# A Mamba and expert layer: convolution with channels on partitions, B and C taps off TensorE, earlier weight loads and routing

## What was changed

Three things are joined. (1) The token convolution is turned: it gives channels on partitions and positions along the free axis, in 5 split products (15 fast matmuls) instead of 20 full-precision matmuls; x is split in a high part by ScalarE and a low part by VectorE, the result is copied by ScalarE and turned back by four transposes. (2) B and C are projected once (3 matmuls instead of 12); their four taps are applied behind it, the last by ScalarE, three by VectorE. x and z change places in the order of the projections. (3) The second expert layers are loaded behind the last projection, the first layers in two parts, and the last unit is routed in its own step; GpSimd's last scatters are reordered. Tiles are laid out anew for this, and the table gets a third entry for each block, the place of the second layer.

```diff
-    ROUTE_AT = [g[-1] + 4 for g in GROUPS]
+    ROUTE_AT = [g[-1] + 4 for g in GROUPS[:-1]]
...
-        splits = [(w_in, [v[:, :] for v in w_in2]), (w_tap, [v[:, :, :] for v in w_tap2])]
+        splits = [(tokw, [v[:, :, :] for v in tokw2]), (w_in, [v[:, :] for v in w_in2]), (w_tap, [v[:, :, :] for v in w_tap2])]
...
-        chunks = (("z", 0, 3), ("x", 0, 2), ("x", 1, 2), ("z", 1, 3), ("bc", 2, 3))
+        chunks = (("x", 0, 2), ("x", 1, 2), ("z", 0, 3), ("z", 1, 3))
...
+                def first_layers(e0, e1):
+                    sp.dma_start(w1v[:, e0:e1, 0:DH], ew1[e0:e1].rearrange("e d h -> d e h")).then_inc(S.wload, 16)
+                    sp.dma_start(w1v[:, e0:e1, DH + NF:EW], rows(eb2[e0:e1].rearrange("e f -> (e f)"), 128)
+                                 .rearrange("p o (e f) -> p (o e) f", f=F)).then_inc(S.wload, 16)
+
+                sp.wait_ge(S.ip_ready, 4 * UNITS)
+                sp.wait_ge(S.pd_ready, UNITS)
+                sp.dma_start(w2.rearrange("p (n d) -> p n d", d=F),
+                             ew2.rearrange("e h d -> (e h) d").rearrange("(n p) d -> p n d", p=128))\
+                    .then_inc(S.wload, 16)
+                sp.wait_ge(S.yg_ready, 2 * UNITS - 2)
+                first_layers(LATE, E)
                 sp.wait_ge(S.po_used, UNITS)
...
+                first_layers(0, LATE)
...
-                    for j in range(4):
-                        t0 = LIN * (j // 2) + CH * (j % 2)
-                        for k in range(5):
-                            p = 128 if k < 4 else 64
-                            last = nc.tensor.matmul(psum[0:CH, 1, j * F:(j + 1) * F],
-                                                    xT[0:p, t0 + 2 * k:t0 + 2 * k + CH], tokw[0:p, k, :],
-                                                    start=(k == 0), stop=(k == 4))
+                    for k in range(5):
+                        last = product(psum[:, 1, 0:UT], [v[:, k, :] for v in tokw2],
+                                       [v[:, :, 2 * k:2 * k + L] for v in xT2], k == 0, k == 4)
+                    last.then_inc(S.convT_psum, 1)
+
+                def conv_rows(a):
+                    pe.wait_ge(S.cT_ready, a + 1)
+                    for j in range(4):
+                        last = nc.tensor.transpose(psum[0:CH, 1, j * F:(j + 1) * F], cT[:, j * CH:(j + 1) * CH],
+                                                   ident[:, :])
                     last.then_inc(S.conv_done, 1)
...
+                def bc_projection(b):
+                    later(pe, S.ip_used, 4 * b)
+                    product(psum[:, 3, 0:UT], [v[:, 512:640] for v in w_in2],
+                            [v[:, :, PADL:] for v in hnT2[b % 2]], True, True).then_inc(S.bc_psum, 1)
...
                     if c is not None: scores(c, 0); decays(c, 0)
-                    if b is not None: dt_projection(b, t); projection(b, 0, None)
+                    if b is not None: dt_projection(b, t); bc_projection(b)
                     if a is not None: x_transposes(a)
-                    if b is not None: projection(b, 1, d)
+                    if b is not None: projection(b, 0, d)
                     if a is not None: conv(a, b)
                     if d is not None: hh_transposes(d, a, t)
-                    if c is not None: mix(c, 0); scores(c, 1); decays(c, 1)
+                    if c is not None: mix(c, 0)
+                    if a is not None: conv_rows(a)
+                    if c is not None: scores(c, 1); decays(c, 1)
                     if m is not None: ranks(m, d)
                     if d is not None: logits(d)
-                    if b is not None: projection(b, 2, None); projection(b, 3, None); x_rows(b)
+                    if b is not None: projection(b, 1, None); projection(b, 2, None); x_rows(b)
                     if d is not None: shared_up(d, b)
+                    if d == UNITS - 1: ranks(len(GROUPS) - 1, d)
                     if c is not None: mix(c, 1)
-                    if b is not None: projection(b, 4, d)
+                    if b is not None: projection(b, 3, d)
                     if c is not None: output(c)
...
+                    nc.scalar.activation(xT2[0][:, :, :], psum[:, 0, :].rearrange("p (b t) -> p b t", b=2),
+                                         ACT.Copy).then_inc(S.x_hi_ready, 1)
...
+                    nc.scalar.activation(cT, psum[:, 1, 0:UT], ACT.Copy).then_inc(S.cT_ready, 1)
...
+                def bc_begin(b):
+                    act.wait_ge(S.bc_psum, b + 1)
+                    later(act, S.bct_ready, b)
+                    nc.scalar.activation(bc_sum.rearrange("p b t -> p (b t)"), psum[:, 3, 0:UT], ACT.Identity,
+                                         scale=cw_bc[:, KC - 1:KC], bias=cb[:, 2:3]).then_inc(S.bc_begun, 1)
+
+                def bc_silu(b):
+                    act.wait_ge(S.bc_used, b + 1)
+                    i = bc_sum.rearrange("p b t -> p (b t)")
+                    nc.scalar.activation(BT[b % 2], i[0:64, :], ACT.Silu)
+                    nc.scalar.activation(CT[b % 2], i[64:128, :], ACT.Silu).then_inc(S.bct_ready, 1)
...
-                    if b is not None: silu(b, 0)
+                    if b is not None: bc_begin(b)
                     if a is not None: x_copy(a)
-                    if b is not None: silu(b, 1)
+                    if b is not None: silu(b, 0)
                     if d is not None: stage(d)
-                    if a is not None: tanh(a)
+                    if b is not None: bc_silu(b)
+                    if a is not None: convT_copy(a)
                     if d is not None: hhT_copy(d)
-                    if a is not None: relu(a)
+                    if a is not None: tanh(a); relu(a)
...
-                    if c is not None: gate(c, 1); rr_of(c); rs8_of(c)
-                    if u is not None: scatter(u, (0, 1))
+                    if c is not None: gate(c, 1)
+                    if c == UNITS - 1: scatter(UNITS - 4, (0, 1))
+                    if c is not None: rr_of(c)
+                    if c == UNITS - 1: scatter(UNITS - 4, (2,))
+                    if c is not None: rs8_of(c)
+                    if u is not None and u < UNITS - 5: scatter(u, (0, 1))
+                    if u == UNITS - 5: scatter(u, range(4))
+                scatter(UNITS - 4, (3,))
+                for u in range(UNITS - 3, UNITS):
+                    scatter(u, range(4))
...
+                def x_rest(a):
+                    dve.wait_ge(S.x_hi_ready, a + 1)
+                    V.tensor_tensor(xT2[1][:, :, :], psum[:, 0, :].rearrange("p (b t) -> p b t", b=2),
+                                    xT2[0][:, :, :].bitcast(fp32), ALU.subtract).then_inc(S.xT_ready, 1)
...
+                def bc_taps(b):
+                    dve.wait_ge(S.bc_begun, b + 1)
+                    u = psum[:, 3, 0:UT].rearrange("p (b t) -> p b t", b=2)
+                    for back in range(1, KC):
+                        o = bc_sum[:, :, back:]
+                        last = V.scalar_tensor_tensor(o, u[:, :, 0:L - back], cw_bc[:, KC - 1 - back:KC - back], o,
+                                                      ALU.mult, ALU.add)
+                        if back < KC - 1:
+                            own(last)
+                    last.then_inc(S.bc_used, 1)
...
                     if c is not None: scans(c, 0)
                     if b is not None: dt_first(b)
+                    if a is not None: x_rest(a)
                     if c is not None: decayed_scores(c, 0)
+                    if b is not None: bc_taps(b)
                     if d is not None: normed(d)
                     if m is not None: choose(m)
                     if b is not None: dt_rest(b)
...
+                    if d == UNITS - 1: choose(len(GROUPS) - 1); slots(len(GROUPS) - 1)
                     if c is not None: skip_add(c, 1)
```

More of the change, by code:

```diff
@@ L138, in audio_tower @@
         cb = sb("cb", [128, 3])
+        cw_bc = sb("cw_bc", [128, KC])
         dtb = sb("dtb", [CH, NH])
@@ L187, in audio_tower @@
         LG = sb("LG", [CH, NCH * E])
-        ARENA = 31770
+        ARENA = 31552
         arena_at = nc.sbuf_base
@@ L226, in audio_tower @@
         pos[0] = 0
-        weights_at = 12800
+        diag2 = take(CH, 2, L)
+        w_out = take(128, 2, F)
+        persist_end = pos[0]
         x_all = take(128, 2 * SEQS, CIN)
@@ L237, in audio_tower @@
         w_in = take(F, 644)
-        w_tap = take(F, KC, 384)
+        w_tap = take(F, KC, 256)
+        tokw = take(128, 5, F)
         iota_i = take(128, E).bitcast(i32)
@@ L241, in audio_tower @@
         iota_b = take(128, 2).bitcast(i32)
[L242 to L255, removed]
+        setup_end = pos[0]
+        pos[0] = persist_end
         L0 = take(CH, NH, L)
@@ L262, in audio_tower @@
         Sq = take(128, 2, UT)
+        Xd = take(CH, 4, DI)
+        dt = [take(CH, 4 * NH) for _ in range(2)]
+        dec = [take(CH, 4, NH) for _ in range(2)]
         st = take(CH, 4, 6)
@@ L275, in audio_tower @@
         s2 = take(CH, 16)
```

(68 more changed lines are left out.)

50 lines of the change are left out of this document (26 added, 24 removed).

## The program it belongs to

```python
# token convolution: K = 9, 64 -> 128 channels
wnorm = jnp.sqrt(jnp.maximum(wsq, 0.0))                    # window norms of x
scale = jnp.where(wnorm < 1.0, 1.0, 1.0 / (wnorm + EPS))[..., None]
v = conv(x, kernel) * scale
y = relu(tanh(|v|) * sign(v) + bias)
# Mamba2: 4 heads of 64, state 64
zxbcdt = layernorm(y) @ in_proj_w                          # z 256, x 256, B 64, C 64, dt 4
xBC = silu(causal depthwise conv of 4 taps(xBC) + conv_b)
h_t = decay_t * h_{t-1} + dt_t * x_t B_t ;  y_t = h_t . C_t
y = (y + D * x) * silu(z);  y = rms_norm(y) * norm_w;  h = h + y @ out_proj_w
# experts: 16 of 128 -> 512 -> 128, two per token, beside a shared one, then a feed-forward
h = layer_norm(layernorm(h)); vals, idx = top_k(softmax((h @ router_w + router_b) / 0.7), 2)
moe = sum of the two chosen experts' outputs + 0.25 * shared(h)
out = x + moe + ff(layer_norm(moe))
```

## Baseline

| | before |
|---|---|
| time of the profiled execution | 1127.81 us |
| its span | 1126.0 us |
| TensorE matmuls (PE) busy | 970.0 us, 86% |
| weight loads (PEld) | 818.4 us, 73% |
| VectorE (DVE) | 740.7 us, 66% |
| ScalarE (ACT) | 432.2 us, 38% |
| GpSimd (POOL) | 568.9 us, 51% |
| mean DMA rate | 52 GB/s |

### Its profile

The page is one execution under the profiler, slowest core; times in us unless marked ns, Lnnn a source line. Parts: engine busy times, 40 slices in busy tenths (PEclk is TensorE's granted clock), DMA queues, the critical chain, the costliest instruction groups (busy, mean ns, idle before and its releaser), DMA issues. The chain is left out here.

```text
span 1126.0 us, 23313 instructions
## 1 busy us (share of the span) xinstructions
PE 970.0 (86%) x6705; PEld 818.4 (73%) x6706; DVE 740.7 (66%) x2269; ACT 432.2 (38%) x1051; POOL 568.9 (51%) x531
## 2 busy tenths in 40 slices
PE   0599999999999999999876249999999999398887
PEld 0477888888788888878755139989989999266665
DVE  4247778788797878878765415555555555388884
ACT  3122333333333333333221125555555555144443
POOL 3034444566676566677553725555555555243343
PEclk9899999999999999999976659999999999699999
DMA  6400000000000000000002922222222221223331
GB/s 132 103 20 2 9 10 11 26 22 21 17 29 29 28 20 22 17 19 20 19 17 112 298 62 67 56 61 59 58 61 63 60 63 48 71 57 81 93 97 37
DMA packets 76303, 59.02 MB, mean 52 GB/s; under 512 B 19200, under 2 KB 67643, under 8 KB 76112
## 3 DMA queue, kind: packets, MB, share of 16 engines
q1 hardware_dynamic: 67696, 41.88, 14.4%
q0 software_dynamic: 8544, 16.34, 4.4%
HBM read 35.62 MB, written 23.81 MB: 53 GB/s over the span
## 5 line engine op out<-in xcount | busy, mean ns | idle before, releaser
L1378 POOL DMA_INDIRECT y_tokens<-arena x139 | 153.6, 1105 | 155.9 <-DVE arena L1401 129.6
L1365 ACT ACTIVATE arena<-psum,arena 128x128 f32<-128x128 f32 x556 | 158.6, 369 | 140.4 <-PE psum L1339 140.4
L1339 PE MATMUL psum<-arena 128*128 128x128 f32 x1112 | 155.1, 283 | 12.7 <-DVE arena L1393 9.7
L1339 PEld LDWEIGHTS psum<-arena 128*128 128x128 f32 x1112 | 136.5, 193 | 25.4 <-DVE arena L1393 12.8
L1352 PE MATMUL psum<-arena 128*128 x1112 | 147.8, 276 | 0.4 <-ACT arena L1365 0.4
L1008 POOL DMA_INDIRECT x_slots<-arena,idx x128 | 127.4, 995 | 36.0 <-issue 33.6
L1393 DVE COPY arena<-arena 128x644 f32 x139 | 72.4, 521 | 107.8 <-DVE arena L1401 69.9
L1352 PEld LDWEIGHTS psum<-arena 128*128 128x128 f32 x1112 | 136.0, 193 | 0.6 <-issue 0.6
L623 PE MATMUL psum<-arena 128*124 128x128 f32 (+1 forms) x640 | 98.4, 298 | 0.7 <-ACT arena L852 0.7
L623 PEld LDWEIGHTS psum<-arena 128*124 128x124 f32 (+1 forms) x640 | 83.6, 193 | 16.7 <-issue 1.8
L603 PE MATMUL psum<-hnT_hi,w_tap_hi 128*128 128x496 f32 x192 | 79.6, 415 | 0.0
(11 more groups left out here) (237 smaller groups left out, 1965.9 us busy)
## 6 DMA issues: line engine op xcount, KB each, us to landing
arena<-x_slots SPq DMA_DIRECT2D x139, 64.5 KB
arena<-y_tokens SPq DMA_DIRECT2D x16, 448.0 KB
arena<-in_x SPq DMA_DIRECT2D x16, 256.0 KB, 2.8
arena<-in_ew SPq DMA_DIRECT2D x1, 4096.0 KB, 14.7
arena<-in_ew SPq DMA_DIRECT2D x16, 256.0 KB, 5.3
out_tokens<-arena SPq DMA_DIRECT2D x16, 224.0 KB
y_tokens<-arena POOLq DMA_INDIRECT x139
x_slots<-zero_src SPq DMA_DIRECT2D x33, 64.5 KB, 3.5
```

Source lines behind the costliest of these rows:

```text
L1339: last = nc.tensor.matmul(psum[:, 2 + b.q % 2, k * 128:(k + 1) * 128], w1_blk[b.q % 4][:, k * 128:(k + 1) * 128], hT[b.q % 2], start=True, ...
L1365: last = nc.scalar.activation(EHT[t.q % 2][:, k * 128:(k + 1) * 128], psum[:, 2 + t.q % 2, k * 128:(k + 1) * 128], ACT.Silu, bias=w1_blk[t ...
L1378: nc.gpsimd.indirect_dma_start(out=y_tokens, out_offset=bass.IndirectOffsetOnAxis(ap=xb[t.q][:, F:F + 1].bitcast(i32), axis=0), in_=YO[t.q ...
```

## Forecast, written ahead of the run

TensorE was taken to bound the long first stage, with VectorE becoming the limit from the fifth step. Sum: 1128 - 8 (first steps) - 8 (stage's end) = 1112, 1 back for pipeline fills: 1113 us, range 1094 to 1132.

## On the chip

The kernel now needs 1.5% more time.

After the change the median is 1144.56 us (ten runs, 1137.19 to 1149.16), against 1127.24 us for the kernel before (ten runs, 1124.51 to 1128.27). The ratio after to before is 1.0148, 95% interval 1.012 to 1.0176. Three of the ten runs lie at 1137 to 1138 us with a mean granted clock of 0.943, the others at 1144 to 1149 with 0.932 to 0.937; what decides between them is open, and even the fastest is slower than the slowest run of before.

What follows compares the result with a forecast made beforehand.

Steps and rivals of the forecast that it cites:

- The price of the steps with routing: From the fifth step on, VectorE becomes the limit: steps with routing 1 to 2 us longer, those without slightly shorter.
- The four first steps at 2 us each, -8: In the first steps VectorE has room (106.24 of 155.00 us), so perhaps four steps give 2 us each: -8.
- The -8 at the stage's end: Six of the 32 last GpSimd scatters move ahead, 7.6 us, and earlier weight loads cease to matter: -8 us.
- The 1 us for longer fills of the pipeline: In the pipeline of the first stage, longer fills give 1 us back, from 1112 to 1113 us.
- 4.1 us a step off TensorE: Each pipeline step: TensorE loses 2.0 us by the turned convolution and 2.1 by B/C, nearly nothing gained from step five.
- The way to slower that I named: VectorE's longer chain makes ten or so middle steps 2 us longer, +20, TensorE's clock falls: 1135 us; slower had chance 0.19.
- my own sum for VectorE: Per pipeline step, VectorE's 27.3 us of 34 become 30, plus about 2.7 us waiting for the norm's round trip.

## Review

### Why the prediction was wrong

The forecast was 1113 us, faster; measured were 1144.56 us against 1127.24, slower by 1.5%. **The main cause is VectorE's three passes for the B and C taps, 2.2 us a step: without them and the waits for them, with all else of the change in place, the kernel took 1115.9 us, 28.7 us less.** With B and C projected with their taps on TensorE again, and the turned convolution kept, it took 1109.2 us. With the old convolution and the taps on VectorE it took 1145.4.

**The price of the steps with routing is the term that failed.** I had said that VectorE would become the limit from the fifth step on, that steps with routing would be 1 to 2 us longer and the others slightly shorter, in all nearly nothing. For the steps with routing the mechanism was right and the size wrong: they got 3.4 to 6.3 us longer (six of them, 29.2 us together), the others stayed at 33.6. I had counted only VectorE's added work, measured at 2.8 us, less its slack, 1.2 us in the trace of before. Two terms were missing:

- The added work slides VectorE's dt polynomial onto GpSimd's bias addition. One operation of 0.17 us with both inputs in SBUF then lasts 1.88 us, until the addition ends, in five of six steps. With that addition made to wait for the polynomial, none of these operations lasted over 0.18 us, and three steps of six took 37.1 to 37.2 us instead of 38.5 to 39.9; the kernel took 1141.3 us, which is within the spread of the change's runs. The Trainium skill, "SBUF — State Buffer", section "Who interferes with whom", says that a VectorE instruction with two SBUF inputs contends with a GpSimd instruction that reads SBUF, and that the lock is exclusive. The trace agrees with the contention; by the recorded starts, which are rough for GpSimd, the operation began 0.54 us ahead of the addition and was held all the same. In the kernel before, the same addition ran beside VectorE's skip and scans, which read one input from PSUM and kept their length. Only in the fifth step did it meet the polynomial: there an operation of 0.17 us took 1.24.
- TensorE's pause ahead of x's rows, 3.15 us (2.35 in the first such step), is followed by a low clock: in the 3.4 us behind it the granted clock was 0.50 to 0.63, and the stretch from x's rows to the second mix took 4.0 to 5.2 instead of 2.7 us, another 1.3 to 2.5 us in each of the six steps.

In the step from 318.0 to 356.3 us this adds up: 2.8 + 1.7 - 1.2 + 1.3 = 4.6 us, and it was 4.7 us longer than the like step of before.

For the steps without routing the reason was wrong too. VectorE was not their limit: with its three passes left out they kept their 33.6 us as well.

**The four first steps at 2 us each, -8, did not come either.** I argued from VectorE's average of 106 of 155 us. They took 3.2 us more (124.9 against 121.7). With the turned convolution and B and C as before they took 115.9, and with the old convolution as well 121.0, so the convolution did save 5.1 us here (and gave it back elsewhere: 1.3 us in the setup and first step, 2.3 in the steps with routing, 1.8 in the others). With the taps merely left out they took 122.6: of the 9 us that the B/C part costs in these steps, VectorE's passes are 2.3, and 6.7 come with the rest of it, its order, ScalarE's pass and their waits, which no run told apart. An average does not show room: what counts is what stands ahead of the operation for which TensorE waits.

**The -8 at the stage's end was right, for the reason given.** From GpSimd's last power in the pipeline to its last scatter the time fell from 42.1 to 34.9 us, -7.3, with 26 scatters behind that power instead of 32. Not foreseen was another -7.3 us in the expert stage, which the diff touches only by where the second layers lie and the third table entry. With this part alone the kernel took 1109.7 us. So the part that I priced at -8 is worth -17; of the two that were to lighten TensorE the convolution is worth 0 (1109.2 against 1109.7) and the B/C part +35. The 1 us for longer fills of the pipeline was small too: behind the last step the way to the last power took 3.9 us more.

**Why the lighter TensorE brought nothing in the steps without routing.** The forecast took 4.1 us a step off TensorE; its busy time in such a step fell from 32.9 to 29.8 us, and the step stayed at 33.6. Before, and with the stage's end alone changed, TensorE waits only 0.6 us in it, for ScalarE ahead of x's rows. With the convolution turned and B/C as before, TensorE reached the router's transposes 2.0 us earlier and gave it all back in a wait of 2.1 us at the same place. That place is tied to GpSimd, whose queue (power, scatters, exponential, scatters, bias) runs unbroken up to the first gate. The bias and the gate in one step of the kernel before, and then with the convolution turned and B/C as before:

```profile
326.12 1.32 POOL L955 TENSOR_TENSOR arena<-arena,tokb 124x512 f32<-124x512 f32 x1
327.36 1.29 POOL L985 TENSOR_TENSOR arena<-arena 128x496 f32<-128x496 f32 x1
```

```profile
288.30 1.31 POOL L992 TENSOR_TENSOR arena<-arena,tokb 124x512 f32<-124x512 f32 x1
289.55 1.25 POOL L1022 TENSOR_TENSOR arena<-arena 128x496 f32<-128x496 f32 x1
```

From step 7 on the gate starts 19.4 to 19.5 us behind the norm's transposes before the change, with the stage's end alone, with the turned convolution and B/C of before, and with the taps left out. Two limits of nearly the same length stood one behind the other, and the page, which names TensorE busy for 98% of the stretch and GpSimd for 63%, shows only the first. GpSimd's 63% is an average: the queue up to the gate has no pause, and the pauses lie behind the gates, where it can't work ahead. With half of the scatters moved out of the queue the gate came 1.3 us earlier and the steps got 0.4 us shorter, to 33.1 to 33.4 us, with the lighter TensorE and with TensorE's work of before alike. What holds them there is, by the trace, power, remaining scatters, exponential, polynomial and scan; no run shows that the remaining scatters are the whole of it.

**The way to slower that I named** (VectorE's chain makes ten middle steps 2 us longer each, TensorE's clock falls, 1135 us) was the one that came about; six steps at 5 us instead of ten at 2. I gave it too small a chance: my own sum for VectorE, 30 us busy and 2.7 us of unavoidable waits in a step of 33.6 on average, left 1 us, and routing puts 5 us more on every second step than on the others.

### What to carry to other kernels

Where work moves from one engine to another, draw the step of the receiving engine in order, in its longest variant, and not its average share: here 80% busy was 89% (30.1 of 33.7 us) in every second step, and 2.8 us more made that step 5 us longer. Before you lighten the busiest engine, look for another queue that runs without a pause up to the same wait; with equal limits the first saving is worth nothing. And when a change joins several parts, time each alone: of these three one was worth -17 us, one 0 and one +35. And where a pause opens on TensorE, look at the clock behind it: here the pauses of 2.4 to 3.2 us in the steps with routing cost 1.3 to 2.5 us on top of themselves.

### What the runs showed of the hardware

- A VectorE operation of 16 columns and 0.17 us, both inputs in SBUF, lasted 1.88 us beside a GpSimd addition of 124x512 (1.3 us), while the same operation ran undisturbed beside GpSimd's indirect scatters. A scaling of 16 columns with a single input was held too: 1.24 us in the fifth step of the kernel before, 1.18 to 1.26 in the steps with routing of a run that brought the addition forward.
- A single pause of TensorE of some 3 us inside dense work was followed by 3.4 us at a granted clock of 0.50 to 0.63, in each of the five steps that have it; matmul stretches behind it took up to 1.8 times as long (in one step 2.36 against 1.83 us, 1.94 against 1.09). Shorter pauses had it as well: 2.24 us ahead of the output projection in all six steps with routing of one run (the projection then took 2.6 to 3.7 us instead of 2.0), 2.4 us ahead of x's rows in four steps of six in another, 2.1 us at the same place in one step of one run and in two of another, while behind most pauses of that length the clock stayed at 1.00. Pauses of 1.5 us there lowered nothing.
- The expert stage of 139 blocks became shorter by 7.3 us (8.7 with the stage's end alone) with the same matmuls and the same transfers, 16.5 instead of 17.0 us for eight blocks. TensorE's busy time is the same (278 us). GpSimd's idle time that the profile puts down to issuing does not explain it: it fell from 25.6 to 7.2 us with the whole change, but was 30.2 with B and C as before, where the stage is just as short (282.7 us). Which of the new place of the second layers, the new table entry or the placing of the code does it is open.
